# The filter stage's loops written out in full on five engines

**Profile.** How to read it: one execution, slowest core, us unless ns; L and a number is a source line. 1 busy time by engine, 2 the same in 40 slices (tenths; PEclk the granted TensorE clock), 3 DMA queues, 4 the chain that set the end, 5 groups by cost and what they waited for, 6 DMA issues and landing times. The chain is left out here.

```text
span 3579.5 us, 86138 instructions
## 1 busy us (share of the span) xinstructions
PE 3249.9 (91%) x37272; PEld 2677.5 (75%) x37272; DVE 1572.3 (44%) x1926; ACT 1662.2 (46%) x1763; POOL 1244.4 (35%) x1018
## 2 busy tenths in 40 slices
PE   6999999569999499999999999999989987699996
PEld 5888888459999466666678776666678763399996
DVE  6777778311111434433764544443675444311111
ACT  3656656245554234444554544444454431356550
POOL 5777778035553102222360001222270000165550
PEclk9999999789999799999999999999999998799998
DMA  0333333587774722212123431211122353777765
GB/s 18 102 108 112 113 109 125 179 217 197 196 198 134 194 66 81 76 66 94 55 99 106 111 124 47 94 71 71 71 86 62 94 154 46 179 211 196 199 185 153
DMA packets 259187, 429.46 MB, mean 120 GB/s; under 512 B 27479, under 2 KB 105817, under 8 KB 257369
## 3 DMA queue, kind: packets, MB, share of 16 engines
q1 hardware_dynamic: 247050, 402.99, 38.9%
q10 hardware_dynamic: 11792, 21.12, 1.6%
HBM read 306.59 MB, written 114.29 MB: 118 GB/s over the span
## 5 line engine op out<-in xcount | busy, mean ns | idle before, releaser
L138 PE MATMUL m_bank<-xn,w 128*128 128x512 f32 x1536 | 618.7, 403 | 31.7 <-DVE m_store L1548 11.7
L139 PE MATMUL m_bank<-xn,w 128*128 128x512 f32 x1536 | 602.9, 393 | 0.0
L140 PE MATMUL m_bank<-xn,w 128*128 128x512 f32 x1536 | 602.4, 392 | 0.0
L757 PE MATMUL c_acc<-c_shifted,c_filt 128*32 128x224 f32 (+8 forms) x11264 | 456.5, 316 | 55.8 <-DVE c_filt L840 50.0
L757 PEld LDWEIGHTS c_acc<-c_shifted,c_filt 128*32 128x32 f32 x11264 | 442.7, 157 | 64.1 <-issue 61.0
L803 POOL TENSOR_TENSOR c_filt<-c_filt 64x1408 f32<-64x1408 f32 x64 | 253.0, 3954 | 607.0 <-DMA c_filt<-filters_dram 607.0
L138 PEld LDWEIGHTS m_bank<-xn,w 128*128 128x128 f32 x1536 | 291.0, 189 | 172.8 <-issue 76.0
L129 ACT ACTIVATE w<-raw_weights 128x2048 fp32r<-128x2048 f32 x96 | 372.7, 3884 | 102.0 <-PE m_bank L140 102.0
L133 DVE TENSOR_TENSOR w<-raw_weights,w 128x2048 fp32r<-128x2048 f32 x86 | 332.9, 3871 | 159.0 <-ACT w L129 159.0
L140 PEld LDWEIGHTS m_bank<-xn,w 128*128 128x128 f32 x1536 | 291.1, 189 | 62.8
L139 PEld LDWEIGHTS m_bank<-xn,w 128*128 128x128 f32 x1536 | 291.3, 190 | 59.6 <-issue 2.2
(11 more groups left out here) (180 smaller groups left out, 6821.7 us busy)
## 6 DMA issues: line engine op xcount, KB each, us to landing
c_shifted<-spectrum_dram SPq DMA_DIRECT2D x256, 270.0 KB, 3.9
filters_dram<-f_stage SPq DMA_DIRECT2D x128, 512.0 KB, 3.5
c_filt<-filters_dram SPq DMA_DIRECT2D x256, 256.0 KB, 4.8
raw_weights<-in_L_conv_Wq SPq DMA_DIRECT2D x16, 2048.0 KB, 8.1
raw_weights<-in_L_conv_Wk SPq DMA_DIRECT2D x16, 2048.0 KB, 8.2
raw_weights<-in_L_conv_Wv SPq DMA_DIRECT2D x16, 2048.0 KB, 8.2
m_qf<-in_L_conv_Wout SPq DMA_DIRECT2D x128, 256.0 KB, 3.9
spectrum_dram<-s_rows SPq DMA_DIRECT2D x128, 136.0 KB, 2.4
```

The source lines that it names most:

```text
L138: pe.matmul(out, w[0], x[0], start=first, stop=False)
L139: pe.matmul(out, w[0], x[1], start=False, stop=False)
L140: return pe.matmul(out, w[1], x[0], start=False, stop=last)
L757: mm = nc.tensor.matmul(acc[k % 2][phase][32 * s:32 * s + 32, 0:B, LAGS * kb:HALF], filt[:, k, phase, :, :, 4 * kb + s].rearrange("p j c - ...
```

**Timings so far.**

| | before |
|---|---|
| time, median of 3 runs | 3580.16 us |
| time of the profiled execution | 3581.35 us |
| its span | 3579.5 us |
| instructions | 86138 |
| TensorE busy | 3249.9 us (91% of the span) |
| VectorE / ScalarE / GpSimd busy | 1572.3 / 1662.2 / 1244.4 us |
| mean granted TensorE clock | 0.961 of full speed |
| packets of the queue named "instruction" (q8) | 308, 5.05 MB |

**Computes.**

```python
a = jnp.pad(denumerator, ((0, 0), (0, 0), (1, 0), (1, 0)), constant_values=1.0)
b = jnp.pad(numerators, ((0, 0), (0, 0), (0, 0), (1, 0), (1, 0)), constant_values=0.0)
H_truncated = jnp.fft.rfft2(b, s=(l1, l2)) / jnp.fft.rfft2(a, s=(l1, l2))
h_truncated = jnp.fft.irfft2(H_truncated, s=(l1, l2))
H = jnp.fft.rfft2(h_truncated, s=(2 * l1, 2 * l2))
H_full = h0 + H[0]
...
x = x + _L0_conv_ref(_gn(x), L0_conv_h0, L0_conv_numerators, L0_conv_denumerator)
x = x + _L1_conv_ref(_gn(x), ...)
x = x + _L2_conv_ref(_gn(x), L2_conv_filters, L2_conv_bias)
x = x + _L3_conv_ref(_gn(x), L3_conv_h0, L3_conv_numerators, L3_conv_denumerator)
```

**Change tried.** Every `Fori` of the stage (one on each of five engines) becomes a Python `for` over the same values, so that the body is written into the program once per turn. The loop variables are then integers and every `wait_ge` gets a constant. The tests on `isinstance(q, int)` become plain comparisons; the same waits remain. No arithmetic, tile, transfer or order of work on an engine differs.

```diff
@@ -245,7 +245,7 @@
                     sp.wait_ge(ab_ready, SETS * (2 * pair + jp) + blk // 2 + 1)
                     store(pair - 1, jp, blk - 1)
 
-            with sp.Fori(1, UNITS // 2) as pair:
+            for pair in range(1, UNITS // 2):
                 step(pair, 0)
                 step(pair, 1)
             for jp in range(2):
@@ -263,7 +263,7 @@
         def second_axis(q, octet):
 
             nc.tensor.wait_ge(rows_ready, q * CHUNKS + min(octet, CHUNKS - 1) + 1)
-            if not (isinstance(q, int) and q == 0 and octet == 0):
+            if q or octet:
                 nc.tensor.wait_ge(prod_ready, q * NB + 2 * octet)
             for part in range(2):
                 if octet < SETS - 1:
@@ -281,7 +281,7 @@
         def to_lags(q, k, g, chunks_before):
 
             if g < LAST:
-                if not (isinstance(q, int) and q == 0):
+                if q > 0:
                     nc.tensor.wait_ge(far_out, q * KB + g - 2)
             elif g > LAST:
                 nc.tensor.wait_ge(lags_low, q * 8 + g - 3)
@@ -359,7 +359,7 @@
             pe.wait_ge(respread_split, 2)
             pe.wait_ge(rows_ready, 2 * CHUNKS)
             step(0, 0, True, True)
-            with pe.Fori(1, UNITS // 2 - 1) as p:
+            for p in range(1, UNITS // 2 - 1):
                 step(2 * p - 1, 1, True, True)
                 step(2 * p, 0, True, True)
             step(UNITS - 3, 1, True, True)
@@ -375,7 +375,7 @@
                     return
                 n, f, s = q * NB + blk, width(blk), blk % DEEP
                 act.wait_ge(ab_ready, q * SETS + blk // 2 + 1)
-                if not (isinstance(q, int) and n < DEEP):
+                if n >= DEEP:
                     act.wait_ge(prod_ready, n + 1 - DEEP)
                     act.wait_ge(mag_ready, n + 1 - DEEP)
                 nc.scalar.activation(den[:, s, 0:f], of_ab(blk, slice(0, 2), 0), ACT.Copy)
@@ -388,14 +388,14 @@
                                      ACT.Copy).then_inc(rows_ready, 1)
 
             def lags_out(q, g):
-                if g == 0 and not (isinstance(q, int) and q == 0):
+                if g == 0 and q > 0:
                     act.wait_ge(far_ready, q * KB)
                 act.wait_ge(mid_ready, q * 8 + g + 1)
                 split_high(nc.scalar, lag_tile(0, g), mid(g % 4).rearrange("p i (k l) -> p i k l", l=LAGS)).then_inc(lags_high, 1)
 
             def slots_out(pair, jp, kb):
                 act.wait_ge(far_ready, (2 * pair + jp) * KB + kb + 1)
-                if kb == 0 and not (isinstance(pair, int) and pair == 0):
+                if kb == 0 and pair > 0:
                     act.wait_ge(stored[jp], 16 * PIECES * pair)
                 nc.scalar.activation(stage[:, jp, :, :, kb, :], far(slot_bank(kb)).rearrange("p g j (c s) -> p g (j c) s", c=2),
                                      ACT.Copy).then_inc(far_out, 1)
@@ -429,7 +429,7 @@
                     rows_out(1, CHUNK_AT[blk], LAST)
             step(0, 0, True)
             step(0, 1, True)
-            with act.Fori(1, UNITS // 2 - 1) as pair:
+            for pair in range(1, UNITS // 2 - 1):
                 step(pair, 0, True)
                 step(pair, 1, True)
             step(UNITS // 2 - 1, 0, False)
@@ -503,7 +503,7 @@
                     dve.wait_ge(respread_split, 1)
                     split_low(nc.vector, respread[:, 1], respread_raw[:], respread[:, 0]).then_inc(respread_split, 1)
             step(0)
-            with dve.Fori(1, UNITS - 1) as q:
+            for q in range(1, UNITS - 1):
                 step(q)
             for g in range(8):
                 lags_rest(UNITS - 1, g)
@@ -529,7 +529,7 @@
                         magnitude(q, blk + 1)
                     pool.wait_ge(num_ready, n + 1)
                     pool.wait_ge(rec_ready, n + 1)
-                    if blk == 0 and not (isinstance(q, int) and q < 2):
+                    if blk == 0 and q >= 2:
                         pool.wait_ge(mid_ready, 8 * (q - 1))
                     for part in range(2):
                         out = spec[:, k, part, :, 8 * blk:8 * blk + 8].rearrange("p n f -> p f n") if blk < 8 else nyq[:, part:part + 1, :]
@@ -542,7 +542,7 @@
 
             combine(0, 0)
             combine(1, 1)
-            with pool.Fori(1, UNITS // 2) as p:
+            for p in range(1, UNITS // 2):
                 combine(2 * p, 0)
                 combine(2 * p + 1, 1)
```

**Predicted.** The prediction took TensorE to bound the filter stage. From 3580.16 us it subtracted 32 us for five TensorE jumps and 2 us more, giving 3546 us, with a range of 3532 to 3560 us.

**Outcome.** The edit saved 1.0% of the run time.

With the loops written out the kernel takes 3550.9 us (median of 4 runs, 3544.1 to 3553.3); the kernel before takes 3587.66 us beside it (median of 4, 3576.76 to 3602.75). The ratio is 0.9896, with a 95% interval of 0.9863 to 0.993. Ratios are taken over undisturbed runs and can differ by up to 0.002 from the quotient of the medians. The prediction was 3546 us with a range of 3532 to 3560 us.

The account below looks back on a forecast made before the run.

Parts of the forecast that it names:

- The step from idle rows to code fetching: Filter stage: TensorE's ten idle pieces ended by no semaphore, 22.0 us, are five loop jumps waiting for its own code.
- The size of a jump: Where two units of TensorE's loop end: each jump back costs 6.4 us, five make 32 us.
- Register waits: In TensorE's loop in the filter stage: waits on register values seem to cost TensorE nothing.
- The other engines' share: Other engines' jumps, possibly in ordinary dips between units: 2 us in the sum, up to 10 us more allowed.
- The feared opposite: Filter stage: five straight-code engines fetch at once beside stores, every unit stalls, about 3644 us; slower by over 0.5%: 0.03.

**Why the prediction was right.**

**The main cause.** TensorE's hardware loop jumped back five times in the filter stage, and each jump cost TensorE, which bounds the stage, 6.0 to 7.2 us; together 32.9 us. With this one loop written out and the other four kept, 15 units of the stage took 540.2 us instead of 573.1 us, and the whole kernel 0.99 of its time before (0.9867 to 0.9932), as with the whole change (0.9896).

**The step from idle rows to code fetching held.** Before any result, ten pauses of TensorE that no semaphore ended, two where every second pair of units meets, were read as five jumps back with TensorE waiting for its own code. Making the loop three turns instead of six left two jumps and four pauses, and 552.3 us. Five jumps back over one or two instructions, added to the changed kernel, cost nothing (537.6 against 538.2 us). So it is not the jump as such that costs, but the jump to code far back. That the cost is the bringing in of that code again is supported by the instruction queue q8: 308 packets with five jumps, 299 with two, 293 with none or with short ones only, three packets of about 16 KB for each long jump. That these packets are the cause and not only company of the stall is an inference from the counts going together. Their times don't settle it: at none of the five jumps is a q8 packet recorded inside one of the two pauses. One follows 0.3 to 0.9 us behind the end of the first pause and one 1.1 to 1.2 us behind the end of the second (at 404.9 and 408.5 us, where the pauses end at 404.53 and 407.32 us). The Trainium skill gives this account of a jump in "Runtime: NRT & Kernel Launch", section "Instruction fetch mechanics": code is fetched ahead in sequence in 16 KiB blocks, and a taken branch to a target outside the window held waits for a DMA. This case's packets agree with the block size (16.4 KB each); the wait for a DMA itself is what no run here shows.

**The size of a jump was right for the right reason.** Its idling alone was 4.4 us (22.0 / 5). The forecast took 6.4 us, out of 6 to 7 us from the distance between stalled stretches less that of ordinary ones, because the granted clock fell as well, to 0.65 and 0.69 in two 6 us stretches. The measured mean is 6.6 us (32.9 / 5). The rest beyond the idling is work at the clock's lower level (1.2 GHz against 2.4). In the kernel before, around the jump at 401 us (length, PE, PEld, DVE, ACT, POOL busy, clock, DMA share, GB/s):

```profile
404.50:407.30 2.80, 1.21 (x2) 0.50 (x3) 0.00 (x0) 0.00 (x0) 0.00 (x0) 0.50 0.02 6
407.30:409.40 2.10, 2.08 (x16) 1.43 (x16) 0.00 (x0) 0.00 (x0) 0.00 (x0) 0.50 0.03 8
409.40:410.60 1.20, 1.20 (x13) 1.20 (x14) 0.00 (x0) 1.01 (x3) 0.00 (x0) 0.50 0.00 0
410.60:412.00 1.40, 1.40 (x30) 1.40 (x28) 1.21 (x3) 1.09 (x4) 0.73 (x1) 0.99 0.98 336
```

The clock fell while TensorE stood in the first pause (0.92 in the mean from 400.2 to 404.5 us) and was at half from the first matmul behind it until 410.6 us. This unit was 6.8 us longer than one without a jump: 4.66 us of pauses, 2.14 us because the sixteen matmuls of the second axis took 1.21 and 2.08 us instead of 1.15 us, and about 0.7 us in the matmuls behind them, less 0.67 to 0.86 us because the ordinary dip falls away in such a unit. Whoever had counted idle time alone would have forecast 22 us of 33.

**Register waits cost TensorE next to nothing, as forecast.** Within the old loop a unit without a jump took 35.88 us; the written-out unit behind the loop took 35.90 us, and with TensorE's loop alone written out the units took 35.87 us in the mean. Only where the other four engines are written out too does a difference show, 35.77 us a unit with TensorE's loop kept against 35.68 us, about 0.1 us.

**The other engines' share was 2 us, in the place that was forecast; its size was luck.** The sum took 2 us for it without a row that gives this number, and allowed up to 10 us more from ordinary dips between units (0.67 to 0.86 us of TensorE idling), in case jumps of the other engines lay in them. The dips are where the 2 us lie. In them TensorE's first `to_lags` matmul waits for the end of GpSimd's quotient. Its waits between 140 and 570 us (us in total, times, longest), before, with TensorE's loop alone written out, and after:

```profile
PE f_ring L297 <- POOL f_spec L541: 5.0, 6, 0.9
```

```profile
PE f_ring L297 <- POOL f_spec L541: 8.9, 12, 0.8
```

```profile
PE f_ring L297 <- POOL f_spec L541: 6.9, 12, 0.9
```

Before, only the six dips without a jump count here, the others are swallowed by the pauses. Writing the other four loops out takes the twelve dips from 8.9 to 6.9 us, which is the 2.0 us that the stage gains by it (540.2 to 538.2 us); the units go from 35.87 us in the mean to 35.68 us. But 6.9 us of the dips stay, so they are mostly not the loops'. With TensorE's loop kept and the four others written out the stage is only 0.9 us shorter than before. Which of the four engines holds these 2 us, and whether by jumps or by register arithmetic, was not tried.

**The feared opposite did not come.** Had five written-out streams been fetched too slowly, every unit would have had a stall, for about 3644 us. Instead no matmul of TensorE waits for issue after the change. GpSimd does show a new one, 10.8 us in 13 pieces between 140 and 570 us; with TensorE's loop alone written out the same instructions stood idle almost as long, 56.7 us against 55.7 us, waiting for VectorE. It fell into time that was idle anyway.

**The remainder.** Forecast was a saving of 34 us, measured are 36.8 us between medians, with run times of the kernel before spread over 26 us; the stage itself gives 34.9 us. The other 1.9 us are within the spread of the runs. That the absolute time came within 5 us of the 3546 us forecast is in part luck: the forecast started from a median of 3580.16 us, which was 3587.66 us with a fourth run and 3600.2 us over 30 runs taken with the experiments.

**What to carry to other kernels.**

The hardware loop on the engine that bounds this stage paid 6.6 us at each jump back over two units of code. Such a price can be read from a trace before anything is changed: look for idle pieces of that engine that end in "issue" and recur with the period of a loop's turn, and take the whole distance between units with and without one, not the idle time alone. Write out, or give fewer and longer turns to, the loop of that engine only; here the four others brought 2 us of 35. Loops over a few instructions cost nothing measurable here, and those of the four engines with time to spare 0.9 to 2 us in all.

**What the runs showed of the hardware that was not expected.**

- A jump back over one or two instructions was not measurable on TensorE: five of them changed 538.2 us to 537.6 us. An equal cost of any jump had been held about as likely.
- Writing the loop out moved less code: 293 instead of 308 packets on the instruction queue q8, three for each long jump beyond the program's own. TensorE's matmul and weight-load records (2 x 37272) over 293 packets are 254 instructions for a packet.
- A turn of four units was no dearer to restart than a turn of two: 5.9 and 6.2 us over a unit without a jump against 6.0 to 7.2 us.
